# One-hot rows of a graph's edges: one compare per row with a scalar per partition, instead of eight rows per two-input compare

**Trace summary.** One profiled execution on the slowest core, in us unless ns is written; L12 is line 12 of the kernel. 1 busy time (PEld: TensorE's weight loads), 2 busy tenths in 40 slices (PEclk: granted clock), 3 DMA queues, 4 the chain that ended last, 5 costly groups with the idle time before them and its releaser, 6 DMA issues.

```text
span 107.2 us, 1599 instructions
## 1 busy us (share of the span) xinstructions
PE 88.8 (83%) x567; PEld 74.7 (70%) x567; DVE 81.5 (76%) x130; ACT 44.1 (41%) x88; POOL 66.4 (62%) x60
## 2 busy tenths in 40 slices
PE   6869995839999697279999999999999999999000
PEld 4535783426886375166999999999999999999000
DVE  0597999998989997998928999969996222226890
ACT  1603679201959473152566551187411111116500
POOL 7475599993999935990669999899991000000050
PEclk9999999999999999655599999999999999999955
DMA  3699910191018166004600005970000000000014
GB/s 32 151 361 403 387 55 0 21 329 47 0 6 317 71 130 261 0 0 149 251 0 0 0 0 193 309 287 2 0 0 0 6 0 0 0 0 0 0 49 147
DMA packets 6091, 10.63 MB, mean 99 GB/s; under 512 B 690, under 2 KB 1218, under 8 KB 6084
## 3 DMA queue, kind: packets, MB, share of 16 engines
q1 hardware_dynamic: 5794, 10.51, 29.3%
q10 hardware_dynamic: 290, 0.02, 0.2%
HBM read 10.01 MB, written 0.52 MB: 98 GB/s over the span
## 4 chain that ended last, share of the span: by engine, by line
PE 53%; DVE 32%; POOL 6%; issue 5%; ACT 1%; DVEq 0%; POOLq 0%
PE bank L781 49%; DVE onehots L533 12%; POOL column L301 3%; PE bank L997 2%; PE bank L862 2%; DVE b_lo L612 2%; DVE work L617 2%; DVE poly_lo L624 2%; POOL rstd L314 1%; DVE temp L656 1%; DVE temp L759 1%; DVE node_lo L664 1%; DVE scale L645 1%; POOL rstd L362 1%; DVE stats L541 1%
## 5 line engine op out<-in xcount | busy, mean ns | idle before, releaser
L319 POOL TENSOR_TENSOR wt_lo<-raw,wt_hi 128x512 fp32r<-128x512 f32 x35 | 51.1, 1492 | 7.7 <-ACT wt_hi L384 7.7
L384 ACT ACTIVATE wt_hi<-raw 128x512 fp32r<-128x512 f32 x36 | 20.5, 619 | 4.9 <-DMA raw<-in_L_gnn_W 4.9
L705 DVE CAST z_hi<-z_sb 128x256 fp32r<-128x256 f32 x16 | 13.0, 811 | 12.4 <-ACT z_sb L475 12.4
L781 PE MATMUL bank<-feat_hi,wt_hi 128*128 128x256 f32 x64 | 17.7, 303 | 0.0
L781 PE MATMUL bank<-feat_hi,wt_lo 128*128 128x256 f32 x64 | 17.4, 300 | 0.0
L533 DVE TENSOR_TENSOR onehots<-edge_b,column 128x2048 bf16<-128x2048 bf16 (+1 forms) x10 | 16.4, 1691 | 0.2
L475 ACT ACTIVATE z_sb<-bank,bias 128x256 f32<-128x256 f32 x16 | 7.5, 472 | 20.9 <-PE bank L781 20.9
L707 DVE TENSOR_TENSOR z_lo<-z_sb,z_hi 128x256 fp32r<-128x256 f32 x16 | 15.6, 974 | 0.6
L781 PE MATMUL bank<-wt_hi,z_lo 128*128 128x256 f32 (+1 forms) x48 | 15.4, 320 | 0.0
L781 PE MATMUL bank<-wt_hi,z_hi 128*128 128x256 f32 (+1 forms) x48 | 15.3, 319 | 0.0
L781 PE MATMUL bank<-wt_lo,z_hi 128*128 128x256 f32 (+1 forms) x48 | 15.2, 317 | 0.0
(11 more groups left out here) (138 smaller groups left out, 131.5 us busy)
## 6 DMA issues: line engine op xcount, KB each, us to landing
raw<-in_L_gnn_W SPq DMA_DIRECT2D x9, 1024.0 KB, 6.1
x_sb<-in_x SPq DMA_DIRECT2D x2, 256.0 KB, 4.4
out<-work SPq DMA_DIRECT2D x4, 128.0 KB, 1.8
edge_i<-in_dst ACTq DMA_DIRECT2D x1, 17.0 KB, 1.8
edge_i<-in_src SPq DMA_DIRECT2D x1, 17.0 KB, 2.0
dw_sb<-_L_gnn_diffusion_weights ACTq DMA_DIRECT2D x1, 2.0 KB, 4.2
temp<-in_L_gnn_b ACTq DMA_DIRECT2D x1, 2.0 KB
bias_rows<-in_L_gnn_b SPq DMA_DIRECT2D x1, 8.0 KB, 10.9
```

Source lines behind the costliest of these rows:

```text
L319: nc.gpsimd.tensor_tensor(wt_lo[:, slot[u], c, :], raw[:, u % RAW, c, :], wt_hi[:, slot[u], c, :].bitcast(F32), ALU.subtract).then_inc(lo_ ...
L384: nc.scalar.activation(wt_hi[:, slot[u], c, :], raw[:, u % RAW, c, :], ACT.Copy).then_inc(hi_done[u], 1)
L705: nc.vector.tensor_copy(z_hi[:, j % ZR, :], z_sb[:, j % ZR, :]).then_inc(z_hi_done, 1)
L781: last = nc.tensor.matmul(bank, stationary, moving, start=start and i == 0, stop=stop and i == len(terms) - 1, skip_group_check=skip_group ...
```

**Starting point.**

| | before |
|---|---|
| median of three runs | 108.65 us (108.58 to 110.26) |
| span of the profiled execution | 107.2 us |
| busy: TensorE, VectorE, ScalarE, GpSimd | 88.8, 81.5, 44.1, 66.4 us |
| one-hots on VectorE (L533) | 10 instructions, 16.4 us |
| subtractions on GpSimd (L319) | 35 instructions, 51.1 us |
| share of the chain that ended last: one-hots (L533) | 12% |

**Reference program.**

```python
edge_index = jnp.stack([src, dst])              # 2 x 4352 node numbers, 0..255
h = jnp.maximum(_layernorm(x), 0.0)
x = x + layer0(h, edge_index)                   # adjacency of 0/1 from the edges, three diffusion steps
h = jnp.maximum(_layernorm(x), 0.0)
x = x + layer1(h, edge_index)                   # segment sums over the edges, 512 -> 2048 -> 512, group norms

# in layer0
adj = zeros(256, 256); adj[row, col] = 1; adj[col, row] = 1; adj += eye
# in layer1 (_gcn_conv)
agg = segment_sum(x[src] * norm[:, None], dst)  # then agg @ W + b
```

**Patch.** The eight rows of two pairs were one `tensor_tensor` compare of 2,048 elements, with the edges and the column numbers both as broadcast bf16 tensors, the two edges of a pair interleaved. Now each row is a `tensor_scalar` compare of 256 elements, whose scalar is an fp32 edge number of the partition. The interleaving goes: the column numbers are 256 instead of 512 elements, and the matmuls read rows whose elements lie side by side. The ring, its waits, the groups and the order on each engine stay.

```diff
-        onehots = sb("onehots", [P, ONEHOTS, 2, N, 2], BF16)
+        onehots = sb("onehots", [P, ONEHOTS, 2, 2, N], BF16)
-        column = sb("column", [P, N, 2], BF16)
+        column = sb("column", [P, N], BF16)
-        edge_b = sb("edge_b", [P, PAIRS, 2, 2], BF16)
+        edge_f = sb("edge_f", [P, 2, ET])
...
-            nc.gpsimd.iota(column[:], [[1, N], [0, 2]], base=0, channel_multiplier=0,
+            nc.gpsimd.iota(column[:], [[1, N]], base=0, channel_multiplier=0,
...
-                nc.vector.tensor_scalar(eye[:, t, :], column[:, :, 0], row[:, t:t + 1], None,
+                nc.vector.tensor_scalar(eye[:, t, :], column[:], row[:, t:t + 1], None,
...
-            after(nc.vector.tensor_copy(edge_b[:].rearrange("p q s e -> p s q e"),
-                                        edge_i[:].rearrange("p s (q e) -> p s q e", e=2)))
+            after(nc.vector.tensor_copy(edge_f[:], edge_i[:]))
...
-                full = [P, 2 * n, N, 2]
-                nc.vector.tensor_tensor(
-                    onehots[:, q % ONEHOTS:q % ONEHOTS + n].rearrange("p q s v e -> p (q s) v e"),
-                    edge_b[:, q:q + n].rearrange("p q s e -> p (q s) e").unsqueeze(2).broadcast_to(full),
-                    column[:].unsqueeze(1).broadcast_to(full), ALU.is_equal).then_inc(onehot_done, n)
+                for k in range(q, q + n):
+                    for e in range(2):
+                        for s in range(2):
+                            last = nc.vector.tensor_scalar(onehots[:, k % ONEHOTS, e, s, :], column[:],
+                                                           edge_f[:, s, 2 * k + e:2 * k + e + 1], None, ALU.is_equal)
+                    last.then_inc(onehot_done, 1)
...
-                        last = nc.tensor.matmul(ps_count[s][:, 0:N], onehots[:, q % ONEHOTS, 0, s * P:(s + 1) * P, e],
-                                                onehots[:, q % ONEHOTS, 1, :, e], start=q + e == 0,
+                        last = nc.tensor.matmul(ps_count[s][:, 0:N], onehots[:, q % ONEHOTS, e, 0, s * P:(s + 1) * P],
+                                                onehots[:, q % ONEHOTS, e, 1, :], start=q + e == 0,
```

**Outcome.** Slower: a run takes 4.0% more time than it did.

The kernel after took 113.14 us (median of four runs, 112.91 to 113.89) against 109.46 us for the kernel before beside it; the ratio is 1.0405, 95% interval 1.0341 to 1.0470. A kernel's executions fall into a faster and a slower state (here the times near 110.3 us of the kernel before are slow ones), and every ratio in this document compares the fast ones alone, so it is not the quotient of the medians. The profiled execution has a span of 111.2 us against 107.2 us.

The account below looks back on a forecast made before the run. VectorE was taken to bound the kernel up to the counts. Its compares ending 1.1 us later and TensorE's half clock adding another 1.6 us made 2.7 us together, hence 111.3 us, range 104.5 to 113.5 us.

Parts of the forecast that it names:

- One compare passes for each subtraction: One-hots after the shift: GpSimd's seven subtractions, some 1.05 us each, let about one compare through between them, 8.4 us in all.
- An eighth of 1.22 us, 0.15 us each, so the work itself hardly changes: VectorE's 68 compares of 256 elements: 0.15 us each, 10.2 us in all, 7.8 us of it after the shift.
- 15 compares pass: VectorE after the shift: 15 of the 52 compares get through before GpSimd begins at 11.91 us.
- The half clock costs 1.6 us: TensorE, starved at under two pairs in 8 us, falls to half clock; the last seven or eight pairs end 1.6 us later.
- The way to the other side: Compares slip through several at a time or don't wait for GpSimd; most of 6.2 us waits go, 104 us; faster 0.30.
- The shorter index row gains little: Start of VectorE, at 3.85 us because of the index row: little gain, since the input rows come no earlier.

**Why the prediction was wrong in size, though right in direction.**

**The cause of the slowdown.** VectorE sets the end of the counting, and its one-hots after the shift take 17.88 us instead of 14.08 us. Taking GpSimd's seven subtractions out of both kernels splits the 3.8 us. Free of them the 52 compares take 10.35 us and the eight groups 7.67 us: 2.7 us are the compares' own cost. The remainder is waiting, 7.5 us against 6.4 us: 1.1 us, because all seven subtractions now lie within the one-hots and hold VectorE up for 1.08 us each, where six did. (Each group of the kernel before held the next subtraction up in turn, and the seventh ended at 24.91 us, behind the last one-hots at 23.75 us.) The shift, the last step of the norm before this stretch, comes 0.4 us earlier, so the compares end 3.4 us later, the adjacency begins 3.7 us later, and the span is 4.0 us longer; the 0.3 us in the middle are TensorE's half clock, and the last 0.3 us come up behind the adjacency and were not traced to one place.

**The compares' own cost shows only together with the waits.** With GpSimd's subtractions out of both kernels, the two took 104.91 and 104.64 us, no difference beyond the scatter. Without the change TensorE was then the slower: the one-hots were ready at 18.11 us and its last pair ended at 20.45 us. With the change they were ready at 19.56 us, just in time for a last pair that ended at 20.23 us. The compares' own 2.7 us cost time only because the waits make VectorE the slowest.

**One compare passes for each subtraction: right.** The forecast took it that a compare with a scalar waits for GpSimd, since two such instructions of 128 elements had taken 1.94 us beside it, and put seven subtractions of 1.05 us, each with a compare of 0.15 us, at 8.4 us. The trace shows seven compares of 1.3 us, 9.0 us in all, each begun with a subtraction and ended with it. The Trainium skill, SBUF — State Buffer, section on who interferes with whom, has it that a `tensor_scalar` may run in a mode that takes the port pair it shares with GpSimd, and that the loser is blocked for the whole instruction. The trace agrees (1.35 us beside a subtraction, 0.28 us otherwise). The form has a part in it: cut into 68 two-input compares of the same 256 elements, the kernel before made its last 52 in 10.59 us without waiting, and the first subtraction beside them took 9.50 us. But one two-input compare of that same kernel waited 1.35 us beside another instruction of GpSimd, so the form alone does not decide.

**"An eighth of 1.22 us, 0.15 us each, so the work itself hardly changes": the step that failed.** An instruction of 2,048 elements has its fixed part once, and dividing it by eight divides that too. Measured, the compares follow each other every 0.196 us, and halving their width brought this to 0.163 us: about 0.13 us of each is fixed, by an estimate from these two widths. The 52 compares of the stretch make 10.35 us instead of the 7.8 us of the sum, and the stretch with its waits 17.88 us instead of 15.1 us; at 0.196 us a compare the forecast's own sum would have come to within some 0.3 us of it. The trace of the kernel before had a warning: two instructions of this form with 256 elements, though with an fp32 output, took 0.62 us together, twice the 0.15 us each. The Trainium skill, VectorE: DVE Perf Modes, section on the TRN2 errata, gives 58 cycles plus the elements over the mode's speed-up, an estimated 0.13 us; the measured pace is half as much again, and the measurement decides. The same slip made 15 compares pass in the 2.24 us before GpSimd began; 12 did.

**The half clock costs 1.6 us: the fall was right, the price was not.** TensorE was busy for 0.20 us between 14 and 16 us, and its clock was half from 18 to 26 us. The forecast had VectorE give it a pair every 0.6 us, four compares of 0.15 us, and the pairs pile up at half clock. VectorE gave it one every 0.8 us, hardly faster than the 0.94 us in which it worked one off, so little piled up. With filler matmuls in the kernel after, which kept the clock whole, the compares took 17.90 us, and the way from the last compare to the adjacency shrank from 2.18 to 1.86 us: 0.3 us. Too small a price for VectorE's own work (1.1 us later forecast, 3.4 us measured) and too large a one for the clock partly cancelled; it is by luck that 111.3 us was not further off.

**The way to the other side** was that the compares slip through several at a time or don't wait for GpSimd at all, and the kernel takes 104 us. They waited, one for each subtraction. The price named holds only where the subtractions cost nothing later either: with seven of them taken out the kernel took 104.64 us. Where two-input compares did not wait but put the subtractions off, the waits came back behind the adjacency, and the kernel took 109.96 us (34 compares) and 112.01 us (68 compares).

**The shorter index row gains little: right.** VectorE began 2.5 us sooner and then idled 1.13 us for the input rows; 0.4 us were left at the shift.

**What to carry to other kernels.**

Cost a split instruction as its elements plus the number of pieces times the fixed part, never as a fraction of the large one; the fixed part is seen in the spacing of short instructions in a row. Before counting that cost, ask what else could hide it: 2.7 us more on VectorE were free as long as TensorE was the slower, and cost their full size once waits for GpSimd had put VectorE behind. And where VectorE and GpSimd share a stretch, count the other engine's instructions and ask which of the two is held up, since making VectorE's part shorter by shutting GpSimd out moved the waits behind the adjacency and won nothing (109.96 and 112.01 us).

**What the runs showed of the hardware that was not expected.**

A run of short two-input compares on VectorE shut GpSimd's subtraction out until the last of them: it took 7.72 us with compares of 512 elements and 9.50 us with 256, where one that is not held up takes some 1.3 us. Instructions of 1,024 and 2,048 elements took turns with it one by one. Yet a few microseconds earlier, in the same two kernels, one short two-input compare waited 1.48 and 1.35 us beside another instruction of GpSimd (512 elements in one partition). Whether the size decides, which engine comes first, or something else in which these stretches differ, such as several compares behind one wait, stays open.

The two forms of compare split their time differently. With a scalar they followed each other every 0.196 us at 256 elements and 0.163 us at 128; with two tensor inputs every 0.335 us at 512 and 0.202 us at 256. By these an estimated 0.13 us of the first form and 0.07 us of the second do not depend on the elements.

The index row's instruction on GpSimd took 2.90 us for 512 elements in the doubled pattern and 0.35 us for 256 in the plain one, eight times less for half the elements.
